# A long convolution whose filters are computed first: the two filter networks apart, with four wrapping steps

## What was changed

Each network gets its own tiles and semaphores (index `f`, 0 for X and 1 for Y). The two halves of the positions, no longer X and Y, lie on the two halves of the partitions, so one instruction of 128x128 holds one network. The angle is taken in turns, `(p + b) * (freq / 2 pi)`, its rounded value is subtracted, and the sine function multiplies by 2 pi. X's rows are stored and read back before Y's, the zeros of the padding are stored early, two of the first large loads go out later, and the first unit of `stage1` begins when the first split part is there. The calls of `warm_up` change.

```diff
-STEPS = 5
+STEPS = 3
 WARM_START = 5
-WARM_LAYER = (6, 8, 8, 30)
+WARM_LAYER = (2, 3, 3)
+WARM_END = 18
...
+            def store_rows(f):
+                for g, part in enumerate(halves):
+                    dst = bass.AP(grev.tensor, f * C * GROW + g * H, [[GROW, C], [1, H]])
+                    sp.dma_start(dst, grow[part, f, :]).then_inc(rows_stored[f], 16)
+
+            for f in range(2):
+                sp.dma_start(nets[:, f, :], networks[f, :, :]).then_inc(nets_landed[f], 16)
...
+            sp.dma_start(dst, idle[:, 0:2 * P].bitcast(F32)).then_inc(zeros_stored, 16)
...
-            for q in range(PAIRS // 2):
+            for q in range(3):
                 load_x(0, q)
             load_side(0, 0)
-            load_side(0, 1)
-            sp.wait_ge(rows_ready, 3)
-            sp.dma_start(grev, grow[:, :]).then_inc(rows_stored, 16)
-            sp.wait_ge(rows_stored, 16)
+            sp.wait_ge(rows_ready[0], 1)
+            store_rows(0)
+            sp.wait_ge(rows_ready[1], 1)
+            store_rows(1)
+            sp.wait_ge(zeros_stored, 16)
+            sp.wait_ge(rows_stored[0], 32)
             first = bass.AP(grev.tensor, 0, [[1, P], [1, S]])
             sp.dma_start(t_stage[:, 0, 0, :], first).then_inc(t_first_landed, 16)
+            sp.wait_ge(rows_stored[1], 32)
             second = bass.AP(grev.tensor, C * GROW, [[1, P], [1, S]])
             sp.dma_start(t_stage[:, 0, 1, :], second).then_inc(t_landed[0], 16)
             load_t(0, 1)
+            load_x(0, 3)
+            load_side(0, 1)
             load_x(0, 4)
...
+            def first_unit():
+                ps, j = psz[:, 0, 0, 0, :], slice(0, P)
+                pe.wait_ge(first_hi, 1)
+                pe.matmul(ps, x_hi[:, 0, 0, j], t_hi[:, 0, 0, :], start=True, stop=False)
+                pe.matmul(ps, x_lo[:, 0, 0, j], t_hi[:, 0, 0, :], start=False, stop=False)
+                pe.wait_ge(first_raw, 1)
+                pe.matmul(ps[:, 0:H], x_raw[:, 0, 0, 1, j], t_raw[:, 0, 0, :], start=False, stop=False)
+                pe.wait_ge(first_split, 1)
+                pe.matmul(ps, x_hi[:, 0, 0, j], t_lo[:, 0, 0, :], start=False, stop=True)
...
             for l in range(LAYERS):
-                for h, t in enumerate(spans):
-                    act.wait_ge(mlp_reduced, 2 * l + h + 1)
-                    nc.scalar.activation(hidden[:, t], reduced[:, t], ACT.Sin).then_inc(mlp_sine, 1)
+                for f in range(2):
+                    act.wait_ge(mlp_reduced[f], l + 1)
+                    nc.scalar.activation(hidden[:, f, :], reduced[:, f, :], ACT.Sin,
+                                         scale=2.0 * PI_INSIDE).then_inc(mlp_sine[f], 1)
...
             for l in range(LAYERS):
+                for f in range(2):
+                    if l == 0:
+                        dve.wait_ge(rate_ready, f + 1)
+                    dve.wait_ge(mlp_product[f], l + 1)
+                    nc.vector.tensor_scalar(turns[:, f, :], layer_product(l, f), cols[f][:, l:l + 1],
+                                            rate[:, f:f + 1], ALU.add, ALU.mult).then_inc(mlp_step[f], 1)
+                    dve.wait_ge(mlp_step[f], STEPS * l + 1)
+                    nc.vector.tensor_scalar(whole[:, f, :], turns[:, f, :], ROUND, ROUND,
+                                            ALU.add, ALU.subtract).then_inc(mlp_step[f], 1)
+                    dve.wait_ge(mlp_step[f], STEPS * l + 2)
+                    nc.vector.tensor_tensor(rest[:, f, :], turns[:, f, :], whole[:, f, :],
+                                            ALU.subtract).then_inc(mlp_step[f], 1)
+                    dve.wait_ge(mlp_step[f], STEPS * l + 3)
+                    nc.vector.tensor_scalar(reduced[:, f, :], rest[:, f, :], 0.5, -0.5,
+                                            ALU.min, ALU.max).then_inc(mlp_reduced[f], 1)
...
+                dve.wait_ge(mlp_product[f], LAYERS + 1)
+                nc.vector.tensor_tensor(backwards(grow[:, f, :]), layer_product(LAYERS, f), decay_sb[:, f, :],
+                                        ALU.mult).then_inc(rows_ready[f], 1)
```

More of the change, by code:

```diff
@@ L16 @@
 TWO_PI = 2.0 * math.pi
-PI_A = 6.28125
-PI_B = TWO_PI - PI_A
 ROUND = 1.5 * 2.0 ** 23
@@ L62, in sem @@
             return ctx.enter_context(nc.semaphore(name))
[L64 to L68, removed]
-        bias_bc = sb("bias_bc", [P, C])
[L70 to L77, removed]
+        nets = sb("nets", [P, 2, networks.shape[2]])
+        zt = [nets[:, f, 0:H] for f in range(2)]
+        weights = [[nets[:, f, H + l * ORDER:H + (l + 1) * ORDER] for l in range(LAYERS + 1)] for f in range(2)]
+        cols = [nets[:, f, H + (LAYERS + 1) * ORDER:] for f in range(2)]
+        rate = sb("rate", [P, 2])
+        decay_sb = sb("decay_sb", [P, 2, H])
+        bias_bc = sb("bias_bc", [P, C])
+        turns = sb("turns", [P, 2, H])
+        whole = sb("whole", [P, 2, H])
+        rest = sb("rest", [P, 2, H])
+        reduced = sb("reduced", [P, 2, H])
+        hidden = sb("hidden", [P, 2, H])
+        grow = sb("grow", [P, 2, H])
         idle = sb("idle", [P, 2 * S], mybir.dt.bfloat16)
@@ L100, in build_program @@
         idle_ready = sem("idle_ready")
-        nets_landed = sem("nets_landed")
+        nets_landed = [sem(f"nets_landed{f}") for f in range(2)]
+        rate_ready = sem("rate_ready")
+        bias_landed = sem("bias_landed")
         tables_landed = sem("tables_landed")
[L103 to L108, removed]
+        mlp_product = [sem(f"mlp_product{f}") for f in range(2)]
+        mlp_step = [sem(f"mlp_step{f}") for f in range(2)]
+        mlp_reduced = [sem(f"mlp_reduced{f}") for f in range(2)]
+        mlp_sine = [sem(f"mlp_sine{f}") for f in range(2)]
+        rows_ready = [sem(f"rows_ready{f}") for f in range(2)]
+        rows_stored = [sem(f"rows_stored{f}") for f in range(2)]
+        zeros_stored = sem("zeros_stored")
         x_landed = [sem(f"x_landed{q}") for q in range(PAIRS)]
@@ L114, in build_program @@
         first_hi = sem("first_hi")
+        first_raw = sem("first_raw")
         first_split = sem("first_split")
@@ L127, in build_program, with layer_product @@
         halves = [slice(0, ORDER), slice(ORDER, P)]
-        spans = [slice(0, H), slice(H, S)]
-        def layer_product(l, h):
-            return psz[:, l % 2, h, 0, 0:H]
+        def layer_product(l, f):
+            return psz[:, l % 2, f, 0, 0:H]
         def side_slot(q):
@@ L158, in load_t @@
                 sp.dma_start(t_stage[:, c, :, :], src).then_inc(t_landed[c], 16)
-            sp.dma_start(nets[:, :], networks).then_inc(nets_landed, 16)
-            sp.dma_start(decay_sb[:, :], decay).then_inc(tables_landed, 16)
-            sp.dma_start(bias_bc[:, :], bias.partition_broadcast(P)).then_inc(tables_landed, 16)
-            for q in range(PAIRS // 2):
+            def store_rows(f):
[4 more added lines that the diff above has]
+                sp.dma_start(nets[:, f, :], networks[f, :, :]).then_inc(nets_landed[f], 16)
+            sp.dma_start(decay_sb[:, :, :].rearrange("p f k -> p (f k)"), decay).then_inc(tables_landed, 16)
+            sp.wait_ge(idle_ready, 1)
+            dst = bass.AP(grev.tensor, S, [[GROW, P], [1, P]])
+            sp.dma_start(dst, idle[:, 0:2 * P].bitcast(F32)).then_inc(zeros_stored, 16)
+            sp.dma_start(bias_bc[:, :], bias.partition_broadcast(P)).then_inc(bias_landed, 16)
+            for q in range(3):
                 load_x(0, q)
             load_side(0, 0)
-            load_side(0, 1)
-            sp.wait_ge(rows_ready, 3)
-            sp.dma_start(grev, grow[:, :]).then_inc(rows_stored, 16)
-            sp.wait_ge(rows_stored, 16)
+            sp.wait_ge(rows_ready[0], 1)
[4 more added lines that the diff above has]
+            sp.wait_ge(rows_stored[0], 32)
             first = bass.AP(grev.tensor, 0, [[1, P], [1, S]])
             sp.dma_start(t_stage[:, 0, 0, :], first).then_inc(t_first_landed, 16)
+            sp.wait_ge(rows_stored[1], 32)
             second = bass.AP(grev.tensor, C * GROW, [[1, P], [1, S]])
@@ L214, in _ @@
             warm_up(WARM_START)
-            pe.wait_ge(nets_landed, 16)
             for l in range(LAYERS + 1):
-                for h, t in enumerate(spans):
+                for f in range(2):
                     if l:
-                        pe.wait_ge(mlp_sine, 2 * (l - 1) + h + 1)
+                        pe.wait_ge(mlp_sine[f], l)
+                    else:
+                        pe.wait_ge(nets_landed[f], 16)
                     for rows in halves:
                         k = slice(rows.start, rows.start + E) if l == 0 else rows
-                        src = zt[k, t] if l == 0 else hidden[k, t]
-                        mm = pe.matmul(layer_product(l, h)[rows, :], weights[l][k, :], src,
+                        src = zt[f][k, :] if l == 0 else hidden[k, f, :]
+                        mm = pe.matmul(layer_product(l, f)[rows, :], weights[f][l][k, :], src,
                                        start=True, stop=True)
```

(40 more changed lines are left out.)

## The computation

```python
def _implicit_filter(z, w1, b1, w2, b2, w3, b3, wo, freq, t, deltas):
    h = jnp.sin(freq * (z @ w1 + b1))
    h = jnp.sin(freq * (h @ w2 + b2))
    h = jnp.sin(freq * (h @ w3 + b3))
    h = h @ wo
    decay = jnp.exp(-t * jnp.abs(deltas))
    return h * decay
...
hx = _implicit_filter(z, Xw1, ..., Xfreq, t, deltas)   # (1, 256, 64)
hy = _implicit_filter(z, Yw1, ..., Yfreq, t, deltas)
k = jnp.einsum('ijk,imk->ijmk', hx, hy)[0]             # one separable filter a channel
k = jnp.transpose(k, (2, 0, 1))
k_f = jnp.fft.rfft2(k, s=(512, 512)) / 512
u_f = jnp.fft.rfft2(x, s=(512, 512))                   # x is (4, 64, 256, 256)
y = jnp.fft.irfft2(u_f * k_f, s=(512, 512))[..., :256, :256]
out = y + x * bias[:, None, None]
```

## Where the time went without the edit

| what | before |
|---|---|
| time, median of 3 (lowest, highest) | 589.17 us (589.04, 589.83) |
| profiled execution: time, span | 589.23 us, 587.4 us |
| busy, share of the span | TensorE 99%, VectorE 81%, ScalarE 46% |
| chain of waits by engine | TensorE 96%, VectorE 1%, DMA 1% |
| weights landed | 3.52 us |
| first matmul of the main part starts | 20.98 us |
| TensorE busy from 50 to 300 us | 250.00 us |
| granted clock of TensorE, all slices | 1.00 |
| DMA, 50 to 300 us | 395 GB/s |

### Its profile

The page is one execution under the profiler, slowest core; times in us unless marked ns, Lnnn a source line. Parts: engine busy times, 40 slices in busy tenths (PEclk is TensorE's granted clock), DMA queues, the critical chain, the costliest instruction groups (busy, mean ns, idle before and its releaser), DMA issues.

```text
span 587.4 us, 11738 instructions
## 1 busy us (share of the span) xinstructions
PE 579.9 (99%) x3800; PEld 520.4 (89%) x3801; DVE 474.6 (81%) x745; ACT 272.3 (46%) x521; POOL 0.2 (0%) x4
## 2 busy tenths in 40 slices
PE   7999999999999999999999999999999999999997
PEld 3799999999999999999999999999999999999996
DVE  5588888888888888888888888888888888888885
ACT  2354454454454454454454454454454454454441
POOL 0000000000000000000000000000000000000000
PEclk9999999999999999999999999999999999999999
DMA  6899999999999999999999999999999999999943
GB/s 241 240 389 416 417 416 416 403 389 393 402 365 408 382 389 382 395 389 387 384 400 374 392 388 393 380 391 393 383 394 384 398 384 380 391 385 386 402 162 143
DMA packets 73304, 218.86 MB, mean 373 GB/s; under 512 B 7376, under 2 KB 24016, under 8 KB 73296
## 3 DMA queue, kind: packets, MB, share of 16 engines
q1 hardware_dynamic: 73296, 218.76, 97.6%
HBM read 151.42 MB, written 67.31 MB: 372 GB/s over the span
## 4 chain that ended last, share of the span: by engine, by line
PE 96%; DVE 1%; DMA 1%; ACT 0%; issue 0%; DVEq 0%
PE psz L233 19%; PE psy L268 15%; PE psy L270 15%; PE psy L269 15%; PE psz L232 10%; PE psz L230 10%; PE psz L231 10%; DMA t_stage<-filters_reversed 1%; DMA nets<-networks 0%; DVE angle L359 0%; PE psz L224 0%; DMA filters_reversed<-grow 0%; DVE nearly L376 0%; DVE partly L371 0%; ACT hidden L298 0%; DVE whole L367 0%
## 5 line engine op out<-in xcount | busy, mean ns | idle before, releaser
L320 ACT CAST z_hi<-psz 128x512 fp32r<-128x512 f32 x256 | 150.2, 587 | 290.9 <-PE psz L233 290.9
L411 DVE TENSOR_TENSOR z_lo<-psz,z_hi 128x512 fp32r<-128x512 f32 x256 | 176.4, 690 | 82.9 <-ACT z_hi L320 82.9
L428 DVE SCALAR_TENSOR_TENSOR y_out<-x_side,bias_bc,psy 128x512 f32<-128x512 f32 x256 | 190.1, 743 | 14.6 <-PE psy L270 0.5
L233 PE MATMUL psz<-t_raw,x_raw 128*128 128x128 f32 x1024 | 196.7, 273 | 0.0
L230 PE MATMUL psz<-t_hi,x_hi 128*128 128x256 f32 x512 | 175.5, 343 | 0.5 <-DVE t_lo L436 0.5
L268 PE MATMUL psy<-z_hi,t_hi 128*128 128x512 f32 x384 | 162.2, 422 | 0.0
L233 PEld LDWEIGHTS psz<-t_raw,x_raw 128*128 128x128 f32 x1024 | 158.9, 191 | 0.0
L270 PE MATMUL psy<-z_lo,t_hi 128*128 128x512 f32 x384 | 150.7, 392 | 0.0
L269 PE MATMUL psy<-z_hi,t_lo 128*128 128x512 f32 x384 | 149.9, 390 | 0.0
L232 PE MATMUL psz<-t_hi,x_lo 128*128 128x256 f32 x512 | 144.9, 283 | 0.0
L231 PE MATMUL psz<-t_lo,x_hi 128*128 128x256 f32 x512 | 144.1, 282 | 0.0
(11 more groups left out here) (27 smaller groups left out, 39.7 us busy)
## 6 DMA issues: line engine op xcount, KB each, us to landing
x_raw<-x_dram SPq DMA_DIRECT2D x128, 512.0 KB, 8.2
x_side<-x_turned_dram SPq DMA_DIRECT2D x128, 512.0 KB, 9.1
out_dram<-y_out SPq DMA_DIRECT2D x128, 512.0 KB, 7.4
t_stage<-filters_reversed SPq DMA_DIRECT2D x63, 256.0 KB, 8.7
nets<-networks SPq DMA_DIRECT2D x1, 258.0 KB, 2.8
t_stage<-filters_reversed SPq DMA_DIRECT2D x2, 128.0 KB, 4.0
filters_reversed<-grow SPq DMA_DIRECT2D x1, 192.0 KB, 2.0
decay_sb<-decay SPq DMA_DIRECT2D x1, 128.0 KB, 2.6
```

The lines of the kernel that those rows point to most:

```text
L233: return pe.matmul(ps[:, 0:H], raw, t_raw[:, c, f, :], start=False, stop=True)
L320: nc.scalar.copy(z_hi[:, s, :, a, :], psz[:, s, a, :, :]).then_inc(z_hi_done, 1)
L411: nc.vector.tensor_tensor(z_lo[:, s, :, a, :], psz[:, s, a, :, :], z_hi[:, s, :, a, :].bitcast(F32), ALU.subtract).then_inc(z_lo_done, 1)
L428: nc.vector.scalar_tensor_tensor(out=y_out[:, q, a, :, :], in0=x_side[:, side_slot(q), a, :, :], scalar=scale, in1=psy[:, s, a, :, :], op0 ...
```

## Forecast, written ahead of the run

TensorE was taken as the limit from 20.98 us on, so only the serial start counted. About 3.1 us gained on X's path, less up to 0.4 us for Y, gave net 2.9 us: 586.3 us, range 585.1 to 587.6.

## On the chip

Change in run time: -0.27%.

| | before | after |
|---|---|---|
| median of 22 executions | 589.17 us | 587.97 us |
| lowest, highest | 589.01, 590.04 us | 586.31, 589.65 us |
| ratio of after to before | | 0.9973, 95% interval 0.9964 to 0.9982 |
| profiled execution: time, span | 589.23, 587.4 us | 586.38, 584.3 us |
| first matmul of the main part | 20.98 us | 17.82 us |

The change makes the kernel faster by 1.2 us, clear of the measurement's uncertainty, but by less than half of the 2.9 us forecast. What stands out is the spread. The executions of before lie within 1.0 us; those of after within 3.3 us: 7 of 22 at 586.3 to 586.6, one at 587.2, 14 from 587.8 to 589.65. The profile came from the quick group. It shows the gain that the change can bring; the experiments ask why most executions don't have it.

The account below looks back on a forecast made before the run.

Parts of the forecast that it names:

- only the start matters: From 20.98 us TensorE is the limit and unchanged; the change is worth how much earlier the first product starts.
- A layer's period of 2.35 us: Network stage: VectorE runs X's four steps, then Y's, near 2.35 us a layer instead of 3.09; 2.2 us saved over three.
- X's rows ready near 11.7 us: End of the network stage: X's rows are ready near 11.7 us, not 14.28 us.
- a fall of the clock before the main part: Fewer idle matmuls and a pause near 1.5 us drop TensorE to half speed: about 590.6 us; slower had chance 0.03.
- Storing in two transfers costs 0.25 us: Store of X's rows: two transfers issued some 0.4 us apart make 2.05 us about 2.3 us, a loss of 0.25.
- the read back stays: Reading X back after the store stays at 3.41 us, landing near 17.3 us, not 19.75 us.
- The first unit on the first split part: Start of main part: first unit needs t_hi alone, not three splitting steps; landing to first matmul 1.23 us becomes effective 0.5.
- A gain of about 3.1 us on X's path: Sum of the savings and losses from the networks to the first product on X's path: about 3.1 us earlier.
- The main part waits up to 0.4 us for Y's matrix: Early main part: Y's matrix is split at 20.4 us, TensorE wants it near 20.1 us; costs up to 0.4 us.

## Afterwards

### Why the prediction was right about the mechanism and wrong about the size

The main cause of the measured outcome: the change moves the first product of the main part 3.16 us forward, from 20.98 to 17.82 us, and most of that reaches the end (586.38 us against 589.23 us, profile against profile). But its sparser fill, 2, 3 and 3 matmuls on zeros behind each network's product, lets the moment at which TensorE's clock rises vary between executions. Of five profiles taken with this fill (two of the changed kernel, one each with a longer fill at the end, with a shorter one, and with two image loads issued before the rows), one has an early rise and four a late one, and the times of the changed kernel, a third of them near 586.4 us, fit that. When it rises late, the fill then takes twice as long, and the next network product waits behind it: the first product starts at 19.77 us, and the kernel takes 588.16 us. With the fill between the products taken out, the clock low all through the stage, the median was 586.58 us, at the quick executions of the changed kernel (586.3 to 586.6 us). The forecast was 586.3 us with a range of 585.1 to 587.6 us; the measured median, 587.97 us, lies above the range, and the gain of 1.2 us is less than half of the 2.9 us forecast.

- *That only the start matters, as the main part is bound by TensorE.* Right. From 50 to 300 us TensorE is busy for 250.00 of 250 us before and after, and the quick profile's span shrinks by 3.1 us, as its first product moves by 3.16 us.
- *A layer's period of 2.35 us, set by VectorE's eight steps, and X's rows ready near 11.7 us.* Right at the higher clock: 2.35 us, and the store of X's rows issued at 11.59 us. This is the step that failed in the other executions. It gave TensorE's own work no term in the period, as if TensorE were free whenever a sine was ready. At the lower clock the fill and the products together take longer than VectorE: two products of 0.62 us and six matmuls on zeros of about 0.46 us are some 4 us a layer, against 2.35 us. A profile of the slower group shows it: Y's sine ready at 7.45 us, Y's product at 8.63 us, X's rows made at 13.23 us, 1.95 us later than in the quick one.
- *The danger is a fall of the clock before the main part.* The right suspect in the wrong place. With eight matmuls on zeros fewer at the end, so a pause of 3.43 us instead of 1.63 us, it happened and cost 1.5 us in the median; with six more, so a pause of 0.57 us, the median stayed, 588.19 us against 588.14 us. In the changed kernel 33 of 34 executions have a mean granted clock of 0.999 or 1.000, and one has 0.996 (588.39 us). So a fall there is rare; in the slower executions the clock had risen late in the network stage. The page "TensorE: Matmul & The Clock Gate" of the Trainium skill, in its Part 1, says that the number of matmuls that a kernel runs at the lower clock at its start varies from run to run. The two profiles of the one unchanged kernel agree: the higher clock from 4.84 us on in one, and only during the fill begun at 9.26 us in the other.
- *Storing in two transfers costs 0.25 us, the read back stays.* The store cost 0.53 us (2.59 us against 2.06 us): the second store goes out 0.6 us after the first, and 32 KB still take 1.89 us where 192 KB took 2.05 us. The read gave back 0.34 us (3.09 us against 3.43 us). Together 0.19 us lost, 0.25 us forecast. The page "DMA: Bandwidth & Descriptors" of the Trainium skill, in its section "Anatomy of one DMA — SWDGE (gpsimd) path", puts the fixed part of a transfer that GpSimd issues near 2 us, whatever its size. The two landings here, issued by SyncE, lie near that: 1.89 and 2.05 us.
- *The first unit on the first split part, 1.23 us to an effective 0.5 us.* Right: 0.55 us from ScalarE's start to the first matmul (1.21 us before), and no wait inside the unit that the profile lists.
- *A gain of about 3.1 us on X's path in all.* The terms of that sum give 3.0 us, with X's read landing near 17.4 us and not 17.3: a slip too small to bear on the outcome. The quick profile's 3.16 us are 2.69 us from the networks, 0.53 us lost at the store, 0.34 us gained at the read and 0.66 us at the first unit.
- *The main part waits up to 0.4 us for Y's matrix.* In neither profile of the changed kernel, whose Y reads took 3.5 and 3.6 us. With six more matmuls on zeros at the end the read took 4.2 us in the profiled execution and the next products came 0.3 us late; with no fill between the products it took 4.75 us, TensorE waited 0.6 us, and they came 0.9 us late. So the term exists and varies.

What stays open: what decides in which executions the clock rises early; what sets the three slowest of the 22 (589.2 to 589.65 us) apart, of which no profile was taken (a late rise, 588.16 us, and a Y matrix 0.9 us late would give about 589.1 us, an estimate from the two profiles named above); and why two of the large image loads, issued before the rows again as in the kernel before, cost the changed kernel 2.7 us in the median. In six of the eight executions with these loads early the mean granted clock was 0.994 to 0.997, as with the pause of 3.43 us, which points to a fall of the clock after its rise, at a place that no profile shows.

### What to carry to other kernels

Work that only keeps TensorE's clock up stands in its queue like any other. In a chain bound by latency, size it by its duration at the lower clock, or leave it out: here slow products without a fill made X's rows 0.23 us later than in the quick execution, and slow products with a fill 1.95 us later. When a change moves the lowest time by 2.7 us and the median by 1.2 us, profile an execution from each group before explaining either. Ask of a fill not only whether it ends before the first product, but whether it is over when each small step before that is ready.

### What the runs showed of the hardware that wasn't expected

- The same program met two clocks in its first 10 us: a product of 0.44 us from 4.84 us on in one execution, 0.69 us until past 8.63 us in another. TensorE was busy almost without a gap until 9.26 us in both.
- The granted clock reads 1.00 throughout the first 10 us of both executions, so the level there had to be read from durations: 0.82 us or 1.46 us for three matmuls of 512 columns. A fall after the rise it does show: 0.50 from 20.3 to 23.0 us after the pause of 3.43 us.
- After a pause of 3.43 us the clock fell 0.3 us after TensorE had started again, and the main part ran at the lower level until about 23.2 us; after pauses of 0.57 us and 1.63 us it didn't.
